# Attention units in groups of three: six banks of scores, one bank each for O and the side jobs, a packed diagonal, and O copied out before the division

## The edit

The diagonal of a chunk becomes three units: 512 columns, 384 and 128 columns of two key tiles packed in one slot, and 256 columns, so that a pair has 36 units. Units go in 12 groups of three with three score slots (six banks); O has one bank and the side jobs share one bank. ScalarE copies a finished O to SBUF and VectorE divides that copy. In a group, ScalarE takes an exp of two units and one of a single unit; where the first two differ in width, each has its own. TensorE does the scores of the next group, one job, the attention of this group and another job. Jobs are placed anew.

```diff
-LEAD = 4
-CBUF = 4
-AHEAD = 2
-PBUF = 8
-ROT = 14
+G = 3
+CBUF = 3
+PBUF = 9
+ROT = 5
...
     units = []
     for c in reversed(range(chunks)):
-        units += [(c, TPC * c + k, P * k) for k in range(TPC)]
-        units += [(c, jt, 0) for jt in reversed(range(TPC * c))]
+        d = TPC * c
+        units.append((c, ((d, 0, 0, CH),), 0))
+        units.append((c, ((d + 1, P, 0, 3 * P), (d + 3, 3 * P, 3 * P, P)), 0))
+        units.append((c, ((d + 2, 2 * P, 2 * P, 2 * P),), 2 * P))
+        units += [(c, ((jt, 0, 0, CH),), 0) for jt in reversed(range(TPC * c))]
     return units
...
+    ROUND = {}
+    for u, (c, _, _) in enumerate(UNITS_OF):
+        late = u // G == first_unit[c] // G and first_unit[c] % G
+        ROUND.setdefault(u // G + (1 if late else 0), []).append(u)
...
     JOBS = [
-        (15, "WT", 0, 1), (16, "WoT", 0, 0), (17, "K", 3, 1), (18, "den", 3, 0), (19, "V", 3, 1), (21, "out", 3, 0),
-        (22, "Q", 3, 1), (24, "K", 2, 1), (26, "V", 2, 1), (30, "den", 2, 0), (31, "K", 1, 1), (33, "out", 2, 0),
-        (34, "V", 1, 1), (35, "Q", 2, 1), (37, "Q", 1, 1), (38, "den", 1, 0), (40, "den", 0, 0), (41, "K", 0, 1),
-        (43, "out", 1, 0), (45, "V", 0, 1), (46, "out", 0, 0), (50, "Q", 0, 1),
+        (10, "den", 3, 0), (11, "WT", 0, 1), (12, "K", 3, 1), (13, "out", 3, 0), (14, "Q", 3, 1), (15, "V", 3, 1),
+        (16, "K", 2, 1), (17, "V", 2, 1), (18, "den", 2, 0), (20, "K", 1, 1), (21, "out", 2, 0), (22, "den", 1, 0),
+        (23, "V", 1, 1), (24, "K", 0, 1), (25, "out", 1, 0), (26, "den", 0, 0), (27, "V", 0, 1), (28, "Q", 2, 1),
+        (29, "out", 0, 0), (30, "Q", 1, 1), (31, "WoT", 0, 1), (32, "Q", 0, 1),
     ]
-
...
+    END = 2 * GROUPS
+    LAST_JOBS = [(10, "den", 3, 0), (13, "out", 3, 0), (15, "fin", 3, 0), (17, "den", 2, 0), (19, "out", 2, 0),
+                 (20, "fin", 2, 0), (22, "den", 1, 0), (END, "den", 0, 0), (END, "out", 1, 0), (END, "fin", 1, 0),
+                 (END, "out", 0, 0), (END, "fin", 0, 0)]
...
-        def O(q):
-            return psum[:, 4 + q % 2, :]
+        O_BANK = psum[:, 6, :]
 
         def side(i, first=False):
 
-            return psum[:, 6 + (i if first else i + NFJ) % 2, :]
+            return psum[:, 6 + i % 2 if first and i < EARLY else 7, :]
+
+        def tail_side(i):
+
+            return psum[:, 7 if LAST_JOBS[i][1] != "out" else 5, :]
...
+            def job(i_in, base, entry, pair, first=False, tail=False):
 
                 _, kind, c, _ = entry
-                bank = side(i_in, first)
+                bank = tail_side(i_in) if tail else side(i_in, first)
                 cols = slice(CH * c, CH * (c + 1))
                 if not first:
-                    pe.wait_ge(side_taken, base + i_in - 1)
+                    pe.wait_ge(side_taken, base + i_in)
+                elif i_in > EARLY:
+                    pe.wait_ge(side_taken, i_in)
...
+            def score(pair, u, fresh=False):
+                c, blocks, _ = UNITS_OF[u]
+                jobs = FIRST_JOBS if fresh else JOBS
+                taken = first_count if fresh else lambda kind, chunk: job_count(pair, kind, chunk)
+                if not (fresh and u < G):
+                    pe.wait_ge(clamp_done, pair * UNITS + u + 1 - G)
+                if u == first_unit[c]:
+                    pe.wait_ge(side_taken, taken(*max(("Q", c), ("K", c), key=lambda e: job_no(jobs, *e))))
+                elif c == CHUNKS - 1 and blocks[0][0] % TPC == TPC - 1:
+                    pe.wait_ge(side_taken, taken("K", blocks[0][0] // TPC))
+                for jt, q, col, width in blocks:
+                    for n, (kp, qp) in enumerate(PRODUCTS):
+                        for a in range(2):
+                            rows = slice(DH * a, DH * (a + 1))
+                            last = pe.matmul(S(u % G)[:, a, col:col + width], K1[rows, kp, P * jt:P * (jt + 1)],
+                                             Qs[rows, qp, CH * c + q:CH * c + q + width],
+                                             start=(n == 0), stop=(n == len(PRODUCTS) - 1))
                 last.then_inc(scored, 1)
...
+                if first and fresh:
+                    pe.wait_ge(side_taken, EARLY)
+                elif first:
+                    pe.wait_ge(o_saved, pair * CHUNKS + rank[c])
+                if c == CHUNKS - 1 and (first or blocks[0][0] % TPC == TPC - 1):
+                    pe.wait_ge(side_taken, taken("V", blocks[0][0] // TPC))
+                for jt, q, col, width in blocks:
+                    for a in ((0, 1), (1, 0))[u % 2]:
+                        o = O_BANK[DH * a:DH * (a + 1), q:q + width]
+                        last = pe.matmul(o, V[:, jt, DH * a:DH * (a + 1)], probs[:, u % PBUF, a, col:col + width],
+                                         start=first, stop=last_one)
                 last.then_inc(pv_done, 1)
...
+            def round_of(pair, g, jobs, base, fresh=False):
+
+
+
+                def jobs_at(place):
+                    for i, e in enumerate(jobs):
+                        if e[0] == place:
+                            job(i, base, e, pair + 1 if e[3] else pair, fresh)
+
+                if g + 1 < GROUPS or jobs is not LAST_JOBS:
+                    for u in range(G * (g + 1), G * (g + 2)):
+                        score(pair + u // UNITS, u % UNITS, fresh)
+                jobs_at(2 * g)
+                for u in ROUND[g % GROUPS]:
+                    attend(pair + g // GROUPS, u, fresh)
+                jobs_at(2 * g + 1)
...
-                act.activation(clamped[:, u % CBUF, :, off:CH], S(u % 2)[:, :, off:CH], ACT.Tanh,
+                act.activation(clamped[:, u % CBUF, :, off:CH], S(u % G)[:, :, off:CH], ACT.Tanh,
                                scale=SCALE / SOFTCLAMP).then_inc(clamp_done, 1)
...
+            def exps(pair, u, n, fresh=False):
+
+
+                off = UNITS_OF[u][2]
+                last = u + n - 1
+                act.wait_ge(clamp_done, pair * UNITS + last + 1)
+                if not (fresh and last < PBUF):
+                    act.wait_ge(pv_done, pair * UNITS + last + 1 - PBUF)
+                    before = last + 1 - PBUF
+                    act.wait_ge(summed, pair * SUMS + sums_before[before] if before >= 0 else
+                                (pair - 1) * SUMS + sums_before[before + UNITS])
+                act.activation(probs[:, u % PBUF:u % PBUF + n, :, off:CH], clamped[:, u % CBUF:u % CBUF + n, :, off:CH],
+                               ACT.Exp, scale=SOFTCLAMP).then_inc(exp_done, n)
+
+            def group(pair, g, fresh=False):
+                u = G * g
+                clamp(pair, u, fresh)
+                clamp(pair, u + 1, fresh)
+                if UNITS_OF[u][2] == UNITS_OF[u + 1][2]:
+                    exps(pair, u, 2, fresh)
+                    clamp(pair, u + 2, fresh)
                 else:
-                    exp_two(pair + s // UNITS, u - 1, fresh)
-                    next_clamp(pair, s, fresh, last)
-
-            clamp(0, 0, True)
-            for s in range(ROT):
-                slot(0, s, True)
+                    exps(pair, u, 1, fresh)
+                    clamp(pair, u + 2, fresh)
+                    exps(pair, u + 1, 1, fresh)
+                exps(pair, u + 2, 1, fresh)
+
+            def save_o(pair, g):
+
+                for c in range(CHUNKS):
+                    if last_unit[c] == max(ROUND[(g - 1) % GROUPS]):
+                        done = pair + (g - 1) // GROUPS
+                        act.wait_ge(pv_done, done * UNITS + last_unit[c] + 1)
+                        act.copy(O_out[:, rank[c] % 2, :], O_BANK).then_inc(o_saved, 1)
...
+                if len(blocks) == 2:
+                    tile = probs[:, u % PBUF, :, :].rearrange("p a (b k) -> p a b k", k=P)[:, :, 0::TPC - 1, :]
+                    keep = causal[:, :, :].unsqueeze(2).broadcast_to([P, 2, 2, P])
+                else:
+                    tile = probs[:, u % PBUF, :, off:off + P]
+                    keep = causal[:, :, :]
+                pool.tensor_tensor(tile, tile, keep, ALU.mult).then_inc(masked, 1)
...
-                    dve.transpose(rden[:, :], den_b[:, :]).then_inc(vchain, 1)
-                    dve.wait_ge(vchain, chain + 3)
-                    dve.wait_ge(pv_done, pair * UNITS + last_unit[c] + 1)
-                    dve.tensor_tensor(OT[:, rank[c] % 2, :], O(rank[c]), rden[:, :], ALU.mult).then_inc(normed, 1)
+                    dve.transpose(rden[:, :], den_b[:, :]).then_inc(rden_ready, 1)
+                    dve.wait_ge(rden_ready, pair * CHUNKS + rank[c] + 1)
+                    if tail:
+                        dve.wait_ge(side_done, last_job("out", 1))
+                        dve.wait_ge(pv_done, ALL_UNITS)
+                        dve.tensor_tensor(OT[:, :], O_BANK, rden[:, :], ALU.mult).then_inc(normed, 1)
+                    else:
+                        dve.wait_ge(o_saved, pair * CHUNKS + rank[c] + 1)
```

(187 more changed lines are left out.)

84 lines of the change are left out of this document (27 added, 57 removed), and 2 rows, old and new, of the table FIRST_JOBS.

## The computation

```python
x = x + 0.5 * ffn(layernorm(x))
x = x + attention(layernorm(x))
x = x + 0.5 * ffn(layernorm(x))

# attention: per head, causal over 2048 tokens
sim = 50.0 * tanh((q @ k.T) * 64 ** -0.5 / 50.0)
attn = softmax(where(causal, sim, float32_min))
out = concat_heads(attn @ v) @ Wo.T

# ffn, with weights rounded to -1, 0, 1
h = gelu(rms_norm(x) @ ternary(w_up).T)
y = rms_norm(h) @ ternary(w_down).T
```

## Where the time went without the edit

| what | value |
| --- | --- |
| median time (range) | 742.69 us (742.1 to 743.93) |
| the profiled execution: its time, its span | 744.27 us, 742.5 us |
| TensorE (PE) busy | 702.3 us, 95% of the span |
| ScalarE (ACT) busy | 596.1 us, 80% |
| VectorE (DVE) busy | 550.1 us, 74% |
| GpSimd (POOL) busy | 265.5 us, 36% |
| tanh, L649 | 320 instructions, 274.3 us; waited 85.4 us for the scores of L427 |
| exp of two units, L669; of one, L660 | 96 and 128 instructions, 184.0 us and 93.9 us |
| the chain that ended last | PE 87%, DVE 8%, ACT 2% |

### One profiled run, no edit

How to read it: one execution, slowest core, us unless ns; L and a number is a source line. 1 busy time by engine, 2 the same in 40 slices (tenths; PEclk the granted TensorE clock), 3 DMA queues, 4 the chain that set the end, 5 groups by cost and what they waited for, 6 DMA issues and landing times.

```text
span 742.5 us, 13925 instructions
## 1 busy us (share of the span) xinstructions
PE 702.3 (95%) x4554; PEld 351.8 (47%) x4554; DVE 550.1 (74%) x847; ACT 596.1 (80%) x678; POOL 265.5 (36%) x207
## 2 busy tenths in 40 slices
PE   2978999999999999999999999999999999999786
PEld 1643545454455444544444544545454454444354
DVE  5356677896789587977787878867895789678853
ACT  3857978888877988798879887988788987999574
POOL 3421224325242434324342343243425242345142
PEclk9997999999999999999999999999999999999999
DMA  3000000000000000000000000000000000000002
GB/s 99 0 12 1 1 5 12 1 2 1 14 0 0 0 14 0 0 0 9 6 0 0 4 11 0 0 4 11 0 0 0 4 0 0 0 1 1 0 1 57
DMA packets 9524, 4.98 MB, mean 7 GB/s; under 512 B 672, under 2 KB 9376, under 8 KB 9504
## 3 DMA queue, kind: packets, MB, share of 16 engines
q1 hardware_dynamic: 8832, 4.20, 2.1%
q10 hardware_dynamic: 672, 0.52, 0.2%
HBM read 3.67 MB, written 1.05 MB: 6 GB/s over the span
## 4 chain that ended last, share of the span: by engine, by line
PE 87%; DVE 8%; ACT 2%; issue 1%; DMA 1%; POOL 0%; DVEq 0%; SPq 0%; ACTq 0%; POOLq 0%
PE psum L446 31%; PE psum L427 29%; PE psum L375 9%; PE psum L381 4%; PE psum L406 4%; PE psum L401 4%; PE psum L315 3%; DVE psums L985 2%; DVE stats L809 1%; DVE X L875 1%; DMA X<-in_L_attn_x_dram 1%; PE psum L304 1%; PE psum L291 1%; PE psum L305 1%; DVE xn L839 1%
## 5 line engine op out<-in xcount | busy, mean ns | idle before, releaser
L649 ACT ACTIVATE clamped<-psum 128x1024 f32<-128x1024 f32 (+1 forms) x320 | 274.3, 888 | 85.6 <-PE psum L427 85.4
L985 DVE TENSOR_TENSOR psums<-psums,probs 128x1024 f32<-128x1024 f32 (+3 forms) x240 | 256.6, 1069 | 65.9 <-POOL psums L775 53.6
L446 PE MATMUL psum<-probs,V 128*64 128x512 f32 (+3 forms) x1280 | 263.0, 532 | 0.0
L427 PE MATMUL psum<-Qs,K 64*128 64x512 f32 (+3 forms) x1920 | 236.3, 378 | 0.4 <-ACT clamped L649 0.4
L427 PEld LDWEIGHTS psum<-Qs,K 64*128 64x128 f32 x1920 | 158.7, 184 | 133.3 <-issue 58.1
L775 POOL TENSOR_TENSOR psums<-psums,probs 128x1024 f32<-128x1024 f32 x48 | 114.3, 2381 | 282.9 <-DVE psums L985 282.9
L669 ACT ACTIVATE probs<-clamped 128x2048 f32<-128x2048 f32 x96 | 184.0, 1916 | 8.5 <-ACT clamped L649 1.3
L768 POOL TENSOR_TENSOR probs<-probs,causal 128x256 f32<-128x256 f32 x128 | 121.0, 951 | 119.7 <-ACT probs L660 118.7
L446 PEld LDWEIGHTS psum<-probs,V 128*64 128x64 f32 x1280 | 87.0, 137 | 140.8 <-issue 129.4
L660 ACT ACTIVATE probs<-clamped 128x1024 f32<-128x1024 f32 (+3 forms) x128 | 93.9, 734 | 0.0
L375 PE MATMUL psum<-xaT,WT 128*64 128x512 f32 x256 | 70.8, 635 | 1.0 <-DVE xaT L945 1.0
(11 more groups left out here) (100 smaller groups left out, 427.6 us busy)
## 6 DMA issues: line engine op xcount, KB each, us to landing
X<-in_L_attn_x_dram SPq DMA_DIRECT2D x4, 256.0 KB, 5.5
out_dram<-X SPq DMA_DIRECT2D x4, 256.0 KB, 2.4
raw_qkv<-in_L_attn_Wq_dram SPq DMA_DIRECT2D x8, 64.0 KB, 1.8
raw_qkv<-in_L_attn_Wk_dram SPq DMA_DIRECT2D x8, 64.0 KB, 1.9
raw_qkv<-in_L_attn_Wv_dram SPq DMA_DIRECT2D x8, 64.0 KB, 2.0
raw_o<-in_L_attn_Wo_dram SPq DMA_DIRECT2D x8, 64.0 KB, 1.9
w_up_nat<-in_L_ffn_w_up_dram ACTq DMA_DIRECT2D x1, 256.0 KB, 4.2
w_dn_nat<-in_L_ffn_w_down_dram ACTq DMA_DIRECT2D x1, 256.0 KB, 5.0
```

The lines of the kernel that those rows point to most:

```text
L427: last = pe.matmul(S(slot)[:, a, off:CH], K1[rows, kp, P * jt:P * (jt + 1)], Qs[rows, qp, CH * c + off:CH * (c + 1)], start=(n == 0), stop ...
L446: last = pe.matmul(o, V[:, jt, DH * a:DH * (a + 1)], probs[:, u % PBUF, a, off:CH], start=first, stop=last_one)
L649: act.activation(clamped[:, u % CBUF, :, off:CH], S(u % 2)[:, :, off:CH], ACT.Tanh, scale=SCALE / SOFTCLAMP).then_inc(clamp_done, 1)
L985: dve.tensor_tensor(total, total, new, ALU.add).then_inc(summed, 1)
```

## Expected

TensorE was taken to bound the middle of the kernel; about 2 us net of waiting removed from each pair, 14 us over seven pairs, gave 729 us, between 714 and 745 (faster 0.70, within 0.3% 0.12, slower 0.18).

## Measured

Run time went up by 3.6%.

The changed kernel takes 770.32 us (median of four executions, 767.52 to 771.85) against 743.09 us before: 1.0363 times the time, 95% interval 1.0324 to 1.0401. It is 27 us slower. The profiled execution took 767.52 us, with a span of 765.8 us against 742.5.

A forecast was written before the change was run, and what follows sets the result against it.

The forecast's parts named there:

- VectorE's work is unchanged: VectorE, busy 63.27 us of an 80 us stretch: the change was to leave its work as it was.
- the way to the other side: Single side bank makes TensorE wait for VectorE: 0.15 us net at most of 22 handovers, about 750 us; slower 0.18.
- TensorE's own work would shrink by 2 us net a pair: TensorE, each head pair: 2 to 4 us of waiting can go, say 2 us net, 14 us over seven pairs.
- hidden waiting: Attention matmuls: 0.96 us per full unit against 0.84 in the clean stretch, some 0.06 of it overlap at borders.
- A round without a job was to be ScalarE's: Old kernel's rounds of two units without a side job: ScalarE bounds them at 3.95 us against TensorE's 3.3.
- A pair's length: One head pair before the change: about 82.7 us, from 69.0 us of tanh and exp lines over ScalarE's busy share.
- ScalarE's added work is hidden: ScalarE, with O's copy and single exps, gains about 1 to 2 us a pair, hidden except in the last pair.

## Review

### Why the prediction was wrong

The forecast was 729 us, between 714 and 745; the kernel takes 770.3. The main cause is that side jobs now share one PSUM bank and VectorE empties it late: TensorE waits 5.2 us in every pair of heads where it waited for nothing before, so a pair takes 81.28 us in place of 78.3. With VectorE's second emptying of a round moved ahead of one addition, and nothing else touched, the kernel took 740.2 us, 30 us less; TensorE's idle time in a pair fell to 1.3 us, and its busy time stayed at 76.1.

**VectorE's work is unchanged, so it was left out of the sum: the step that failed.** The single side bank was named as the way to the other side, at 0.15 us net for most of the 22 handovers, 750 us, with a chance of 0.18 for slower. Both sizes were wrong. The loss sits at five handovers, of 2.04, 1.47, 1.15, 0.33 and 0.19 us, where VectorE has a chain, additions or a wait for a mask in its fixed order ahead of the emptying. A busy share of four fifths says how much VectorE does, not when it comes to a certain bank; the order in the code does. Written down beside TensorE's order, the weights' job and the K job after it have 2.35 us of scores between them, while VectorE, from the moment the weights stood in the bank, had 1.4 us of its chain and 2.4 us of additions still to do. In the old order two banks hid this: the kernel before with one side bank, and nothing else changed, took 783.1 us against 742.5. The Trainium skill, Perfetto Trace Analysis, section Matmuls, advises that independent groups of matmuls rotate through PSUM banks so that the emptying of one overlaps the next; the trace agrees, by those 40 us.

**One of the five waits is not the bank's alone.** The 2.04 us before the first K of a pair come with the new job list: it puts K right behind the job that transposes its weights, where the old one had another job between them, and K needs the copy of these weights. With two side banks, and one job put between the scores of a group, K still waited about 2.2 us a pair. With VectorE's emptying moved it waited 0.8 us, and with two side banks and the scores kept together 0.3 us, where scores waited for tanh ahead of it. Of the 5.2 us, about 3.2 are waits for the bank alone and 2.0 this one.

**TensorE's own work would shrink by 2 us net a pair: right in size, by luck.** Without its visible waits a pair of the changed kernel takes 81.3 - 5.2 = 76.1 us, 2.2 us less than the 78.3 before. But the forecast took these 2 us from hidden waiting, and both readings that it rested on were wrong. A pair was put at 82.7 us, 2 to 4 us above 78 to 80 us of work, and takes 78.3 with no idle time at all. And attention was said to wait because a full unit costs 0.96 us on average against 0.84 in a clean stretch; the attention row of that stretch, 1.72 us or 0.86 a unit, is of one unit of 512 columns and one of 384, and two full units take 1.89 us, 0.95 a unit. A round without a job was to be ScalarE's, at 3.95 us. Here is one, and then one with a job (start, duration, line: L427 makes scores, L446 attention, L375 a side job):

```profile
637.93 1.66 PE L427 MATMUL psum<-Qs,K 64*128 64x512 f32 x12
639.52 1.94 PE L446 MATMUL psum<-probs,V 128*64 128x512 f32 x8
641.39 1.65 PE L427 MATMUL psum<-Qs,K 64*128 64x512 f32 x12
642.98 1.08 PE L375 MATMUL psum<-xaT,WT 128*64 128x512 f32 x4
643.88 1.89 PE L446 MATMUL psum<-probs,V 128*64 128x512 f32 x8
645.70 1.49 PE L427 MATMUL psum<-Qs,K 64*128 64x512 f32 x12
```

It takes 641.39 - 637.93 = 3.46 us, and its scores and attention, 1.59 and 1.87 us from start to start, take as long as those of the round with a job, 1.59 and 1.82: no hidden waiting is seen in it.

What the saving fits is the number of changes between scores and other matmuls. Scores of a pair went from 29.50 to 27.53 us and attention from 32.86 to 31.26, with no matmul less, and 12 rounds a pair replace 20: 2.2 us over 8 rounds is 0.28 us each. Putting one job between the scores of a group, which adds two changes, made the same round 0.37 us longer, a pair 81.5 us in place of 77.45, and the kernel 768.9 us in place of 740.2. That this is the whole saving was not tried by itself. The third score buffer is what lets groups of three run: with two buffers, and the three scores of a group together, scores waited 42.8 us for tanh and the kernel took 790.7 us. The Trainium skill, TensorEngine Tiling (Array Packing), section Key Properties, says that changing the tiling mode drains TensorE. Scores here use 64 rows and the jobs 64 columns of the array; the 0.37 us for two changes fit that, but no run changes the mode alone.

**A pair's length was read too long.** 82.7 us came from the sums of ScalarE's tanh and exp lines, 69.0 us a pair, over its busy share. Tanh and exp overlap where one follows the other, so the lines' sum is more than ScalarE's busy time, which is 65.7 us in a pair (183.51 to 261.81). The distance between equal events, 78.3 us, is the length.

**ScalarE's added work is hidden: right, as far as the waits show.** It is busy for 615.5 us in place of 596.1, copies of O included, 2.4 us a pair where 1 to 2 were forecast, and still waits 71.8 us for scores; attention matmuls wait 0.0 us. No run took these copies away.

The account of the 23.3 us between the profiled spans: from the first copy of transposed weights in the loop to the last, six pairs, 491.1 us in place of 472.0, so 19.1 us. Six times 3.0 us makes 17.9; about 3.4 is the clock told of below; and 2.2 go off, because the first of these pairs took 80.5 us before. The rest, about 4 us, lies in the pairs before and behind these. The kernel with the emptying moved is still 11 us above the forecast; its 1.3 us of waiting in each of seven pairs are 9 us of that.

### What to carry to other kernels

When a buffer that two engines hand back and forth goes from two to one, write both engines' orders side by side and find, for each handover, what the emptying engine does first: a few places with 1 to 2 us each cost more than all the rest gained. Then move the emptying before building anything else; here two swapped lines were worth 30 us. Take the length of a repeated stage from the distance between equal events, not from sums of a group over a busy share. And before a row of a timeline becomes a price, find out how wide its instructions are: the row of 1.72 us prints 128x512, and half of its matmuls are 384 columns wide.

### What the runs showed of the hardware

- Changes between scores and other matmuls cost time that shows as busy: 0.37 us for two of them in a round of 6.73 us.
- After the 2.04 us wait the granted clock fell in two of the seven pairs, from full speed (2.4 GHz) to the lower level (1.2 GHz) and back: 0.80 and 0.86 on average in the stretches from 520 and from 525 us, after 1.00. In the five other pairs the same wait left it at 1.00. The K job behind the wait took 1.53 us and the attention of three units 4.04 us, where an undisturbed pair has 1.08 and 2.74, and the pair 83.0 us in place of 81.28.

```profile
515.00:520.00 5.00, 5.00 (x39) 2.93 (x37) 4.79 (x9) 4.57 (x5) 0.00 (x0) 1.00 0.00 0
520.00:525.00 5.00, 2.96 (x14) 0.94 (x12) 3.22 (x5) 4.65 (x5) 2.35 (x1) 0.80 0.00 0
525.00:530.00 5.00, 5.00 (x26) 1.97 (x24) 3.64 (x4) 0.95 (x2) 1.94 (x1) 0.86 0.00 0
```

- VectorE's first copy of a chunk's probabilities slowed from 912 to 1323 ns on average (L1007; it was L983). Beside GpSimd's masks one took 1.68 us; with GpSimd idle one took 0.70 us. First two lines of VectorE from the timeline, then two of GpSimd:

```profile
431.18 1.68 DVE L1007 COPY psums<-probs 128x1024 f32<-128x1024 f32 x1 [1.29 <-POOL probs L779]
...
454.03 0.70 DVE L1007 COPY psums<-probs 128x1024 f32<-128x1024 f32 x1
```

```profile
430.33 3.13 POOL L779 TENSOR_TENSOR probs<-probs,causal 128x256 f32<-128x256 f32 x3 [1.15 <-ACT probs L668]
...
452.86 1.05 POOL L779 TENSOR_TENSOR probs<-probs,causal 128x256 f32<-128x256 f32 x1 [4.12 <-ACT probs L668]
```
